# Attention block: causal mask by extra stack rows and a select, sums and values buffered by pair

**Profiler page.** One profiled execution on the slowest core, in us unless ns is written; L12 is line 12 of the kernel. 1 busy time (PEld: TensorE's weight loads), 2 busy tenths in 40 slices (PEclk: granted clock), 3 DMA queues, 4 the chain that ended last, 5 costly groups with the idle time before them and its releaser, 6 DMA issues.

```text
span 173.5 us, 3939 instructions; the slowest of 8 cores (171.0 to 173.5 us)
## 1 busy us (share of the span) xinstructions
PE 161.3 (93%) x1451; PEld 118.4 (68%) x1451; DVE 114.7 (66%) x273; ACT 93.8 (54%) x203; POOL 61.4 (35%) x109
## 2 busy tenths in 40 slices
PE   6999999799769999999999999998999999999992
PEld 6988999478235554545454544455899999999991
DVE  4696698595793879997998479378355555565111
ACT  3287627242844859586787848763754444441111
POOL 8980040046640204230512155220006666665400
PEclk9999999999987999999999999999999999999999
DMA  5999202667828412374457307770013510000003
GB/s 152 218 330 332 91 32 77 171 155 159 177 84 185 145 54 57 74 292 122 189 163 276 116 7 222 195 249 3 0 17 108 152 44 0 4 0 0 0 0 121
DMA packets 11684, 20.69 MB, mean 119 GB/s; under 512 B 2530, under 2 KB 5090, under 8 KB 11538
## 3 DMA queue, kind: packets, MB, share of 16 engines
q1 hardware_dynamic: 11666, 20.46, 40.3%
HBM read 18.32 MB, written 2.10 MB: 118 GB/s over the span
## 4 chain that ended last, share of the span: by engine, by line
PE 75%; DMA 7%; issue 6%; DVE 5%; SPq 4%; ACT 2%; DVEq 0%; ACTq 0%
PE banks L1347 18%; PE banks L1238 10%; PE banks L1359 9%; PE banks L1215 8%; PE banks L1173 7%; PE banks L1255 4%; PE banks L1086 4%; DMA x_in<-in_x_keys 3%; DMA q_rows<-q_rows_dram 3%; PE banks L1098 3%; PE banks L1130 2%; PE banks L1218 2%; PE banks L1078 2%; DVE masked L908 2%; SPq L388 1%
## 5 line engine op out<-in xcount | busy, mean ns | idle before, releaser
L908 DVE CUSTOM_DVE_ANT_0 masked<-banks,mask 128x1024 bf16<-128x1024 f32 (+3 forms) x64 | 45.8, 752 | 14.0 <-PE banks L1173 13.6
L684 ACT ACTIVATE probs<-banks 128x512 f32<-128x512 f32 (+3 forms) x88 | 40.4, 527 | 17.7 <-PE banks L1218 15.1
L1173 PE MATMUL banks<-k_stack,q_stack 112*128 112x512 bf16 (+1 forms) x96 | 24.9, 328 | 5.0 <-DVE maxima L908 4.7
L1215 PE MATMUL banks<-q_stack,k_stack 115*128 115x512 bf16 (+1 forms) x96 | 28.6, 330 | 0.9 <-ACT probs L684 0.8
L1347 PE MATMUL banks<-xn_hi,up_hi 128*128 128x256 f32 (+1 forms) x88 | 24.9, 283 | 0.4 <-DVE xn_lo L1044 0.4
L1347 PE MATMUL banks<-xn_hi,up_lo 128*128 128x256 f32 (+1 forms) x88 | 24.9, 283 | 0.0
L1347 PE MATMUL banks<-xn_lo,up_hi 128*128 128x256 f32 (+1 forms) x88 | 24.9, 282 | 0.0
L562 POOL CAST wd_hi<-wd_raw 128x512 fp32r<-128x512 f32 (+1 forms) x8 | 9.7, 1208 | 27.5 <-PE banks L1359 27.5
L1238 PE MATMUL banks<-probs,v_all 128*32 128x256 f32 (+7 forms) x448 | 18.8, 298 | 0.0
L1173 PEld LDWEIGHTS banks<-k_stack,q_stack 112*128 112x128 bf16 x96 | 8.0, 98 | 14.7 <-DVE maxima L908 7.1
L1215 PEld LDWEIGHTS banks<-q_stack,k_stack 115*128 115x128 bf16 x96 | 9.2, 97 | 12.5 <-ACT probs L684 6.1
(11 more groups left out here) (134 smaller groups left out, 297.7 us busy)
## 6 DMA issues: line engine op xcount, KB each, us to landing
up_raw<-in_wgu_t SPq DMA_DIRECT2D x10, 512.0 KB, 5.1
wd_raw<-in_wd_t SPq DMA_DIRECT2D x10, 256.0 KB, 3.7
x_in<-in_x_keys SPq DMA_DIRECT2D x8, 256.0 KB, 6.5
q_rows<-q_rows_dram SPq DMA_DIRECT2D x8, 192.0 KB, 3.8
k_stack<-k_rows_dram SPq DMA_DIRECT2D x6, 192.0 KB, 4.3
w_in<-in_wqkv_t SPq DMA_DIRECT2D x1, 1024.0 KB, 11.6
wo_in<-in_wo_t SPq DMA_DIRECT2D x4, 256.0 KB, 2.9
k_rows_dram<-k_parts SPq DMA_DIRECT2D x2, 384.0 KB, 3.4
```

The lines of the kernel that those rows point to most:

```text
L684: act.activation(probs[:, (NS * n + j) % PRING, at:at + cols], ring_ps[i % ERING][:, 0:cols], ACT.Exp, scale=SCALE).then_inc(ring_read, 1)
L908: dve.tensor_tensor_reduce(masked[:, i % MRING, 0:w], max_ps[:, b0:b0 + w], mask[:, SEQ - w:], 1.0, NEG, ALU.add, ALU.max, maxima[:, n % 2 ...
L1173: mm = pe.matmul(max_ps[:, b0 + k0:b0 + k1], q_stack[s][0:STACK, g * GCOLS:(g + 1) * GCOLS], k_stack[0:STACK, n, k0:k1], start=True, stop= ...
L1215: mm = pe.matmul(ring_ps[i % ERING][:, at:at + cols], k_stack[0:STACKM, n, t * P:(t + 1) * P], q_stack[s][0:STACKM, q0:q0 + cols], start=T ...
```

**Old kernel.**

| What | Value |
|---|---|
| time, median of 3 runs | 174.08 us (173.67 to 174.26) |
| the profiled execution: its own time, and its slowest core's span | 175.26 us, 173.5 us (core 3; the others 171.0 to 172.1) |
| busy of that span: TensorE (PE), VectorE (DVE), ScalarE (ACT), GpSimd (POOL) | 161.3, 114.7, 93.8, 61.4 us |
| chain that ended last, by engine | PE 75%, DMA 7%, issue 6%, DVE 5% |
| mask products (L1218) | x64, 8 in each head |
| loop over heads in that execution | about 53 to 114 us for the heads after the first |

**Reference program.**

```python
logits = jnp.einsum('bhqd,bhkd->bhqk', q, k) * scale
logits = jnp.where(causal[None, None], logits, jnp.finfo(logits.dtype).min)
attn = jax.nn.softmax(logits, axis=-1)
out = jnp.einsum('bhqk,bhkd->bhqd', attn, v)
...
x = x + _L0_attn_ref(_layernorm(x, axis=-1), ...)
x = x + _L0_ffn_ref(_layernorm(x, axis=-1), ...)   # silu(gate) * up, then down
```

**Modification.** For all heads but the first, and but for the last two tiles of the last head, the mask product is dropped. Its place is taken by eight more rows in both stacks, 115 to 122: in row t, `k_stack` is one at the keys of tile t that belong to later cores' tokens, and `q_stack` is -3e38 at the queries of tile t, so the diagonal unit's own product hides those keys. What stays to be hidden, the 32x32 triangles of own tokens against own tokens, GpSimd sets to zero in the probabilities by an `affine_select` of 32 partitions x 128 columns behind the exponential (`clear`); `times_values` waits for it. The rows are loaded by five DMAs. `o_sums` and `o_vals` get a second buffer, by pair. The two inversions of a pair move from one head to two, and GpSimd's `normalise_pair` moves: for the first two pairs behind the select of tile 4 in the next odd head, for the third from head 6 to head 7.

```diff
...
 STACKM = STACK + PARTS
+STACKL = STACKM + SEQ // P
 SLOTS = 4
...
 PAIR_OF_ONES = float(np.array([0x3F803F80], np.uint32).view(np.float32)[0])
+PAIR_OF_NEGS = float(np.array([0xFF62FF62], np.uint32).view(np.float32)[0])
 DVE_TILES = (1, 3, 5, 7)
...
 RING_AT = {what: i for i, what in enumerate(RING)}
+FIRST_UNIT = {j: min(e for e in range(NU) if UNITS[e][0] == j) for j in range(NS)}
 LAST_UNIT = {j: max(e for e in range(NU) if UNITS[e][0] == j) for j in range(NS)}
 MAX_AFTER = {0: [(1, 3)], 1: [(1, 2), (1, 1)], 2: [(1, 0)], 3: [(2, 7)], 4: [(2, 6)], 6: [(2, 5)], 8: [(2, 4)]}
+
+
+def hidden_by_pe(n, t):
+
+    return n == 0 or n == NKV - 1 and t >= ST - 2
+
+
+def step_of(t):
+    return min(t, NS - 1)
+
+
+def cleared_count(n, t):
+
+    return sum(not hidden_by_pe(m, u) for m in range(n + 1) for u in range(ST) if (m, u) <= (n, t))
 def max_at(n, g):
...
         neg_max_t = sb("neg_max_t", [PARTS * ST, P], BF16)
-        o_vals = sb("o_vals", [P, 2, OWN])
-        o_sums = sb("o_sums", [P, 2, OWN])
+        o_vals = sb("o_vals", [P, 2, 2, OWN])
+        o_sums = sb("o_sums", [P, 2, 2, OWN])
         sums = sb("sums", [P, OWN])
...
             sp.dma_start(half_rows[:, :], v_rows).then_inc(masks_in, 16)
+            sp.wait_ge(const_set, 2)
+            sp.dma_start(k_stack[STACKM:STACKL, :, :].bitcast(F32), k_later.to_broadcast([ST, NKV, SEQ // 2])
+                         ).then_inc(later_in, 16)
+            for s in range(SLOTS):
+                sp.dma_start(q_stack[s][STACKM:STACKL, :].bitcast(F32), q_tiles).then_inc(later_in, 16)
             store_k(0)
...
                 pool.tensor_scalar(parts[2], max_rest[:, 1, :], -1.0, None, ALU.mult).then_inc(neg_split, 1)
+            def clear(n, t):
+
+                if hidden_by_pe(n, t):
+                    return
+                j = step_of(t)
+                own = probs_of(n, j, t)[0:GR, 0:GCOLS].rearrange("p (h r) -> p h r", r=GR)
+                pool.wait_ge(ring_read, RING_AT["exp", n, FIRST_UNIT[j]] + 1)
+                pool.affine_select(out=own, in_=own, compare_op=ALU.is_ge, fill=0.0, base=0, pattern=[[0, GH], [1, GR]],
+                                   channel_multiplier=-1).then_inc(cleared, 1)
+
             def join_sums(pair):
                 pool.wait_ge(o_copied, 4 * pair + 4)
-                pool.tensor_tensor(o_sums[:, 0, :], o_sums[:, 0, :], o_sums[:, 1, :], ALU.add).then_inc(sums_joined, 1)
-                pool.tensor_tensor(o_vals[:, 0, :], o_vals[:, 0, :], o_vals[:, 1, :], ALU.add).then_inc(vals_joined, 1)
+                sums_of, vals_of = o_sums[:, pair % 2, :, :], o_vals[:, pair % 2, :, :]
+                pool.tensor_tensor(sums_of[:, 0, :], sums_of[:, 0, :], sums_of[:, 1, :], ALU.add).then_inc(sums_joined, 1)
+                pool.tensor_tensor(vals_of[:, 0, :], vals_of[:, 0, :], vals_of[:, 1, :], ALU.add).then_inc(vals_joined, 1)
             def normalise_pair(pair):
                 pool.wait_ge(vals_joined, pair + 1)
-                pool.tensor_tensor(attn[:, pair, :], o_vals[:, 0, :], sums[:, :], ALU.mult).then_inc(attn_done, 1)
+                pool.tensor_tensor(attn[:, pair, :], o_vals[:, pair % 2, 0, :], sums[:, :], ALU.mult).then_inc(attn_done, 1)
             def split_down(i):
...
             for n in range(NKV):
+                clear(n, 0)
                 if n + 1 < NKV:
                     split_neg_max(n + 1)
+                clear(n, 1)
                 if n >= 2 and n % 2 == 0:
                     join_sums(n // 2 - 1)
-                if n >= 2 and n % 2 == 0:
-                    normalise_pair(n // 2 - 1)
+                if n == NKV - 1:
+                    normalise_pair(LAST_PAIR - 1)
+                for t in range(2, ST):
+                    clear(n, t)
+                    if t == 4 and 3 <= n < NKV - 1 and n % 2:
+                        normalise_pair(n // 2 - 1)
                 for i in DOWN_AT.get(n, ()):
...
                     act.wait_ge(masks_in, 32)
-                if pair:
-                    act.wait_ge(sums_moved, pair)
-                    act.wait_ge(attn_done, pair)
-                act.activation(o_sums[:, odd, :], o_ps, ACT.Copy, scale=half_rows[:, 1 - odd:2 - odd]).then_inc(o_copied, 1)
-                act.activation(o_vals[:, odd, :], o_ps, ACT.Copy, scale=half_rows[:, odd:odd + 1]).then_inc(o_copied, 1)
+                if pair >= 2:
+                    act.wait_ge(attn_done, pair - 1)
+                act.activation(o_sums[:, pair % 2, odd, :], o_ps, ACT.Copy, scale=half_rows[:, 1 - odd:2 - odd]).then_inc(o_copied, 1)
+                act.activation(o_vals[:, pair % 2, odd, :], o_ps, ACT.Copy, scale=half_rows[:, odd:odd + 1]).then_inc(o_copied, 1)
             def split_up(i):
...
                     dve.wait_ge(attn_done, pair)
-                dve.stream_shuffle(sums[:, :], o_sums[:, 0, :], swap).then_inc(sums_moved, 1)
+                dve.stream_shuffle(sums[:, :], o_sums[:, pair % 2, 0, :], swap).then_inc(sums_moved, 1)
             def invert_half(pair, a):
...
                             move_sums(n // 2 - 2)
-                        if g in (5, 4):
-                            invert_half(n // 2 - 2, 5 - g)
+                        if g == 4:
+                            invert_half(n // 2 - 2, 0)
+                    if n >= 5 and n % 2 and g == 5:
+                        invert_half(n // 2 - 2, 1)
             def split_up(i):
...
                     pe.wait_ge(neg_in[s], neg_count(n))
+                if n == 1 and e == 0:
+                    pe.wait_ge(later_in, 16 * (1 + SLOTS))
                 at = 0
                     diagonal = q0 == GCOLS * t
-                    mm = pe.matmul(ring_ps[i % ERING][:, at:at + cols], k_stack[0:STACKM, n, t * P:(t + 1) * P],
-                                   q_stack[s][0:STACKM, q0:q0 + cols], start=True, stop=not diagonal)
-                    if diagonal:
+                    by_product = diagonal and hidden_by_pe(n, t)
+                    rows = STACKL if diagonal and not by_product else STACKM
+                    mm = pe.matmul(ring_ps[i % ERING][:, at:at + cols], k_stack[0:rows, n, t * P:(t + 1) * P],
+                                   q_stack[s][0:rows, q0:q0 + cols], start=True, stop=not by_product)
+                    if by_product:
                         mm = pe.matmul(ring_ps[i % ERING][:, at:at + GCOLS], ident16[:, :], hidden[:, :], start=False, stop=True)
...
                 pe.wait_ge(ring_read, RING_AT["exp", n, LAST_UNIT[j]] + 1)
+                if not hidden_by_pe(n, tiles[-1]):
+                    pe.wait_ge(cleared, cleared_count(n, tiles[-1]))
                 if j == 0 and n == 0:
...
     masks = np.stack([later.T, later]).astype(np.float32)
+    tile_of = np.eye(ST, dtype=np.float32)[:, None, :, None]
+    after = (place >= GR * (c + 1)).astype(np.float32)[::2]
+    k_later = (tile_of * after).reshape(ST, 1, SEQ // 2) * np.float32(PAIR_OF_ONES)
+    q_tiles = (tile_of * np.ones(GCOLS // 2, np.float32)).reshape(ST, COLS // 2) * np.float32(PAIR_OF_NEGS)
     return (order, np.ascontiguousarray(np.tile(cos_t, (NKV, 1))), np.ascontiguousarray(np.tile(sin_t, (NKV, 1))),
-            np.ascontiguousarray(masks))
+            np.ascontiguousarray(masks), np.ascontiguousarray(k_later), np.ascontiguousarray(q_tiles))
 def kernel(L0_attn_hidden_states, L0_attn_Wq, L0_attn_Wk, L0_attn_Wv, L0_attn_Wo, L0_ffn_w_gate, L0_ffn_w_up,
...
```

More of the change, by code:

```diff
@@ L144, in max_room, with build @@
     return 0
-def build(nc, x_keys, x_own, wqkv_t, wo_t, wgu_t, wd_t, cos_t, sin_t, masks, v_rows, out):
+def build(nc, x_keys, x_own, wqkv_t, wo_t, wgu_t, wd_t, cos_t, sin_t, masks, v_rows, k_later, q_tiles, out):
     with ExitStack() as ctx:
@@ L246, in build @@
         masks_in = sem("masks_in")
+        later_in = sem("later_in")
+        cleared = sem("cleared")
         const_set = sem("const_set")
@@ L1004, in last_head @@
                     dve.wait_ge(attn_done, pair)
-                dve.scalar_tensor_tensor(o_sums[:, 0, to], o_last[a], half_rows[:, 0:1], o_sums[:, 0, to], ALU.mult, ALU.add
+                dve.scalar_tensor_tensor(o_sums[:, LAST_PAIR % 2, 0, to], o_last[a], half_rows[:, 0:1], o_sums[:, LAST_PAIR % 2, 0, to], ALU.mult, ALU.add
                                          ).then_inc(sums_joined, 1)
-                dve.scalar_tensor_tensor(o_vals[:, 0, to], o_last[a], half_rows[:, 1:2], o_vals[:, 0, to], ALU.mult, ALU.add
+                dve.scalar_tensor_tensor(o_vals[:, LAST_PAIR % 2, 0, to], o_last[a], half_rows[:, 1:2], o_vals[:, LAST_PAIR % 2, 0, to], ALU.mult, ALU.add
                                          ).then_inc(vals_joined, 1)
                 dve.wait_ge(sums_joined, pair + a + 1)
-                dve.stream_shuffle(sums[:, to], o_sums[:, 0, to], swap).then_inc(sums_moved, 1)
+                dve.stream_shuffle(sums[:, to], o_sums[:, LAST_PAIR % 2, 0, to], swap).then_inc(sums_moved, 1)
             def last_values(a):
@@ L1017, in last_values @@
```

(7 more changed lines are left out.)

**Estimate beforehand.** The prediction took TensorE's program order to set the end in the loop over heads. Its terms, -2.2 - 0.4 + 0.6 + 1.5 = -0.5 us, gave 173.6 us, with a range of 171.9 to 175.2 us.

**After the run.** Run time went up by 2.4%.

| | before | after |
|---|---|---|
| time, median | 174.26 us (5 runs) | 178.83 us (5 runs, 177.86 to 179.52) |
| ratio | 1 | 1.0235, 95% interval 1.0187 to 1.0283 |
| span of the profiled execution, slowest core | 173.5 us | 177.8 us (core 6; the others 175.3 to 176.9) |
| select (L576) | - | x54, 19.2 us busy; shortest 297, median 298, longest 1,225 ns |
| first values of head 0 to first values of head 6, median of the cores | 47.62 us | 46.14 us |

The account below looks back on a forecast made before the run.

Parts of the forecast that it names:

- Dropping the mask products: Loop over heads: 54 of 64 mask products go, six and a half heads' worth on TensorE's path, about -2.2 us.
- waiting for each head's last two selects: In six heads TensorE waits an estimated 0.1 us for GpSimd's last two selects before multiplying by values: +0.6 us.
- Spreading the inversions: One VectorE inversion of 0.95 us moves to heads with room; two heads regain 0.2 us each: -0.4 us.
- The third pair's normalisation: Last head: TensorE's projection of the third pair waits for values normalised behind GpSimd's selects and down-weight split: +1.5 us.
- The strongest way to the other side: Selects run late in every head, GpSimd slowing beside VectorE; TensorE waits 0.3 us more in seven heads: 175.7 us.

**Why the prediction was wrong.**

The change made the kernel 2.35% slower, because in the last head and a half GpSimd's selects ran into VectorE's splits of the up weights (each a cast and a subtraction) and took up to 1.23 us instead of 0.30 us, TensorE waited for GpSimd twice, and its clock fell to the lower level behind the waits. This stretch, from the values of head 6 to the first up product, went from 21.9 to 27.5 us. The forecast was 173.6 us, 0.5 us faster, and it was wrong in the size of this term and in the direction of the sum.

- *Dropping the mask products gives 2.2 us in the loop, less 0.6 us of waiting for each head's last two selects.* Right in kind, and a little too large. From the values of head 0 to those of head 6 the change gave 47.62 - 46.14 = 1.5 us, of which the pair buffers with the moved inversions and normalisations, run without the new mask, gave 0.4 us, so 1.1 us came from the mask, where the forecast has about 1.5 us for that part of the loop. In each of heads 1 to 5 the last products with values were waited for: they took 0.81 to 0.88 us in the chain of waits instead of 0.69 us, where 0.1 us of waiting had been estimated.
- *Spreading the inversions gives 0.4 us.* Right for the heads: 0.39 us with the pair buffers and the moved work alone, and after the whole change even and odd heads are equally long, 7.6 us. But with that part alone the end stretch was 0.32 us longer than before (22.22 us), which the forecast did not have.
- *The third pair's normalisation, queued behind selects and a split in GpSimd's program, costs 1.5 us.* This step failed: the term was sized at 1.5 us, and the stretch lost 5.6 us. The place and the order of the queue were right, and TensorE's wait there was 1.70 us. That this wait came so near is in part luck: the split took 1.26 us instead of 2.31 us and the normalisation 0.71 us instead of 1.04 us, while the four selects took 3.36 us together instead of 1.2 us. Three things were missing from the term:
  - Three of the four selects around that split took 1.08, 0.75 and 1.23 us, each ending 0.16 us behind a subtraction or a cast of VectorE's. So TensorE waited already 1.16 us before the last values of head 6. With two of VectorE's three splits held back until the normalisation was done, and GpSimd's order unchanged, the two waits fell from 1.16 and 1.70 us to 0.41 and 0.78 us, and the stretch took 23.7 us.
  - The waits brought the granted clock down. With transposes put into them the clock stayed at 2.4 GHz and the stretch took 25.4 us: 2.1 us of the loss are the clock's, 3.5 us the waits'. The forecast took each product at its duration at full clock.
  - GpSimd's remaining splits of down weights, now later, held up VectorE's multiplication for the last pair (1.17 us instead of 0.29 us), and TensorE waited 0.69 us for it.
- *The strongest way to the other side: GpSimd slows beside VectorE, 0.3 us in each of seven heads.* The mechanism was the right one, but not its place. In heads 1 to 5 VectorE mostly reads row scores from PSUM, and 36 of 40 selects took 0.30 us beside it, the other four at most 0.50 us, behind a copy within SBUF. What held them up for long were the casts and float32 subtractions from SBUF, at the end only. The trace before had shown this: GpSimd's split of 2.31 us there (106.00 to 108.31 us) began beside such a subtraction (105.96 to 107.18 us); a split of the same size took 1.26 us after the change. The forecast took over its 2.31 us and left the selects around it at 0.29 us.

The Trainium skill's page "SBUF — State Buffer" (section "SBUF: two separate sides") says that a VectorE operation with two SBUF inputs and a GpSimd operation that reads SBUF take a shared port pair as an exclusive lock, so that the later one blocks for the whole of the other; the trace agrees, with selects of 1.08 and 1.23 us ending 0.16 us behind the subtractions. VectorE's casts, with one input in SBUF, show the same in this trace: a select of 0.75 us ended 0.16 us behind a cast, and a cast took 2.29 us (0.63 us elsewhere) around GpSimd's split.

No single reordering explains the loss by itself. Putting the normalisation back in head 6 brought the stretch to 23.8 us, holding VectorE's splits back to 23.7 us, each because the second wait shrank and the clock stayed up; keeping mask products in the last head and a half brought it to 22.5 us. That last kernel's time was that of the kernel before (ratio 1.0003, 0.9966 to 1.0039), so the loss belongs to the selects at the end. Why that kernel's time shows nothing of the 0.9 us that its two stretches are shorter than before is not shown. A cost of the five loads of the extra rows does not show: without them the loop's first product started at 32.96 us, and with them, the splits held back, at 33.00 us.

**What to carry to other kernels.**

Before work is moved to GpSimd, look in the timeline at what VectorE does in that very stretch: beside row maxima that read their scores from PSUM a select of 0.30 us kept its price, while beside a float32 operation with two SBUF inputs it took up to four times as long, and beside a float32 cast within SBUF two and a half times. Price a wait of TensorE in two parts: the wait itself, and what the products behind it cost if the granted clock falls (here about 3.5 and 2.1 us). And where one engine's program order carries work for several consumers, follow the whole queue at the end of a loop, where other work begins to overlap.

**What was not expected of the hardware.**

Behind waits of 1.16, 0.74 and 1.70 us within 5 us, with TensorE busy 1.37 of 4.95 us, the granted clock fell to 0.50, for about 7 us on core 6 and three other cores and for about 3.5 us on the remaining four (mean clock from 98 to 124 us: 0.87 and 0.93). Against the same kernel with transposes in its waits this cost 2.6 to 2.9 us on the first four cores and 1.4 to 1.6 us on the others. The Trainium skill's page "TensorE: Matmul & The Clock Gate" (section "Part 1: The HAM clock gate") says that the clock gate follows how busy the engine has been recently; the trace agrees, as 25 transposes that compute nothing of use kept the clock at 1.00 through the same waits.
